# Loads of the next stage issued inside layer norms and preceding blocks, and layer 1's absorbed weights made inside its attention block

## The diff under test

The norm, the router and the experts take a callback for SyncE, and the loads are issued there. The first block of layer 0 loads one pair of context rows instead of four; the second and the head's output weights come in the norm, the third and fourth in the attention block. The tensors of layer 1's attention (context, mask, bias) and feed-forward are allocated ahead of layer 0 and loaded during layer 0's experts. Layer 1's norm loads the weights of the heads, and the attention block makes the absorbed weights: `n_all` ahead of the query units, `m_all` between them. The mask is turned into columns there too, the statistics are spread between the units, and the clearing is told in three steps. The blocks `load_columns`, `masked_columns` and `absorbed_weights` of layer 1 go. The rest of the kernel is unchanged.

```diff
-def layernorm(nc, c, name, src, dst, eps, gamma=None, beta=None, add_to=None, double=False, twice=False):
+def layernorm(nc, c, name, src, dst, eps, gamma=None, beta=None, add_to=None, double=False, twice=False,
+              on_sync=None, on_pool=None):
...
                     pool.tensor_tensor(rstd[:, a:b], var[:, a:b], c["half_neg"][:, a:b], ALU.pow).then_inc(rstd_ready, 1)
+                if on_pool is not None:
+                    on_pool(pool)
+
+            if on_sync is not None:
+                @block.sync
+                def _(sp):
+                    on_sync(sp)
...
+def expert_tensors(space, name, dram, E, HT):
+    return {k: space.sb(f"{name}_{k}", [128, E, HT, 128]) for k in dram}
+
+
+def load_expert(sp, raw, dram, e, w_loaded):
+    for k in dram:
+        sp.dma_start(raw[k][:, e], dram[k][:, e]).then_inc(w_loaded[e], 16)
+
+
 def load_experts(nc, space, name, dram, E, HT, columns=()):
...
-    raw = {k: space.sb(f"{name}_{k}", [128, E, HT, 128]) for k in dram}
+    raw = expert_tensors(space, name, dram, E, HT)
     w_loaded = [space.sem(f"{name}_w_loaded{e}") for e in range(E)]
...
             for e in range(E):
-                for k in dram:
-                    sp.dma_start(raw[k][:, e], dram[k][:, e]).then_inc(w_loaded[e], 16)
+                load_expert(sp, raw, dram, e, w_loaded)
     return raw, w_loaded, columns_loaded
...
+            if spec.get("on_sync") is not None:
+                @block.sync
+                def _(sp):
+                    spec["on_sync"](sp)
+
             @block.gpsimd
...
-def router(nc, c, name, src, spec, gatesT, sel, loaded):
+def router(nc, c, name, src, spec, gatesT, sel, loaded, on_sync=None):
...
                 pool.iota(idx_i[:, :, :], [[0, TT], [1, E]], base=100, channel_multiplier=0).then_inc(made, 1)
+
+            if on_sync is not None:
+                @block.sync
+                def _(sp):
+                    on_sync(sp)
...
-def layer0_ffn(nc, c, i):
+def layer0_ffn(nc, c, i, on_sync):
     with Space(nc) as sp_:
+        E, HT = 8, 4
+        dram = {"w1": i["L0_wg"], "wu": i["L0_wu"], "w2": i["L0_wd"]}
         wr = sp_.sb("L0r_wr", [128, 1, 7])
-        raw, w_loaded, loaded = load_experts(nc, sp_, "L0f", {"w1": i["L0_wg"], "wu": i["L0_wu"], "w2": i["L0_wd"]}, 8, 4,
-                                             [(wr[:, :, :], i["L0_wr"])])
-        layernorm(nc, c, "L0f_ln", c["xT"], c["hT"], 1e-5)
+        raw = expert_tensors(sp_, "L0f", dram, E, HT)
+        loaded, w_loaded = sp_.sem("L0r_loaded"), [sp_.sem(f"L0f_w_loaded{e}") for e in range(E)]
+
+        def first_loads(sp):
+            sp.dma_start(wr[:, :, :], i["L0_wr"]).then_inc(loaded, 16)
+            for e in range(3):
+                load_expert(sp, raw, dram, e, w_loaded)
+
+        def other_loads(sp):
+            for e in range(3, E):
+                load_expert(sp, raw, dram, e, w_loaded)
+
+        layernorm(nc, c, "L0f_ln", c["xT"], c["hT"], 1e-5, on_sync=first_loads)
         gates, sel = sp_.sb("L0f_gates", [71, T], BF16), sp_.sb("L0f_sel", [71, 7, 128], BF16)
-        router(nc, c, "L0r", c["hT"], {"E": 7, "wr": wr, "loads": 1}, gates, sel, loaded)
+        router(nc, c, "L0r", c["hT"], {"E": 7, "wr": wr, "loads": 1}, gates, sel, loaded, on_sync=other_loads)
         split_experts(nc, c, "L0f", c["hT"], {
-            "E": 8, "hid": 4, "func": ACT.Silu, "EG": 7, "gates": gates, "sel": sel, "raw": raw, "w_loaded": w_loaded})
-
-
-def layer1_attention(nc, c, i):
-    layernorm(nc, c, "L1x_ln", c["xT"], c["hT"], 1e-5)
+            "E": E, "hid": HT, "func": ACT.Silu, "EG": 7, "gates": gates, "sel": sel, "raw": raw, "w_loaded": w_loaded,
+            "on_sync": on_sync})
+
+
+def held_attention(nc, space, i):
+
+    return {
+        "ctx": [space.sb(f"L1_ctx{k}", [KP, KT, D]) for k in range(2)],
+        "ctx_loaded": [nc.alloc_semaphore(f"L1_ctx_loaded{k}") for k in range(2)],
+        "mask": space.sb("L1_mask", [128, B * QT], I32),
+        "bias": space.sb("L1_bias", [128, 1]),
+        "loaded": nc.alloc_semaphore("L1_held_loaded")}
+
+
+def load_held(sp, held, i):
+    for k in range(2):
+        sp.dma_start(held["ctx"][k][:, :, :], i["ctx"][k]).then_inc(held["ctx_loaded"][k], 16)
+    sp.dma_start(held["mask"][:, :], i["mask_q"]).then_inc(held["loaded"], 16)
+    sp.dma_start(held["bias"][:, :], i["L1_bout"]).then_inc(held["loaded"], 16)
+
+
+def held_ffn(nc, space, i):
+
+    dram = {"w1": i["L1f_w1"], "w2": i["L1f_w2"]}
+    return {
+        "dram": dram, "raw": expert_tensors(space, "L1f", dram, 1, 4), "w_loaded": [nc.alloc_semaphore("L1f_w_loaded")],
+        "b1": space.sb("L1f_b1", [128, 4]), "b2": space.sb("L1f_b2", [128, 1]),
+        "loaded": nc.alloc_semaphore("L1f_b_loaded")}
+
+
+def load_held_ffn(sp, held, i):
+    load_expert(sp, held["raw"], held["dram"], 0, held["w_loaded"])
+    sp.dma_start(held["b1"][:, :], i["L1f_b1"]).then_inc(held["loaded"], 16)
+    sp.dma_start(held["b2"][:, :], i["L1f_b2"]).then_inc(held["loaded"], 16)
+
+
+def layer1_attention(nc, c, i, held):
     with Space(nc) as sp_:
-        n_all, m_all = sp_.sb("L1_n", [128, H, D]), sp_.sb("L1_m", [128, H, D])
-        cols = sp_.sb("L1_cols", [128, B * QT])
-        bias = sp_.sb("L1_bias", [128, 1])
-        load_columns(nc, "L1b", [(bias, i["L1_bout"])])
-        masked_columns(nc, c, "L1m", i["mask_q"], cols)
-        absorbed_weights(nc, c, "L1w", {k: i[f"L1_{k}"] for k in ("wqT", "wkT", "wvT", "wo")}, 64, -(64 ** -0.5),
-                         n_all, m_all)
+        left, right = sp_.sb("L1_left", [128, H, D]), sp_.sb("L1_right", [128, H, D])
+        w_loaded = [sp_.sem(f"L1_w_loaded{k}") for k in range(2)]
+
+        def weights(sp):
+            for k, (l, r) in enumerate((("wqT", "wkT"), ("wvT", "wo"))):
+                sp.dma_start(left[64 * k:64 * k + 64, :, :], i[f"L1_{l}"]).then_inc(w_loaded[k], 16)
+                sp.dma_start(right[64 * k:64 * k + 64, :, :], i[f"L1_{r}"]).then_inc(w_loaded[k], 16)
+
+        layernorm(nc, c, "L1x_ln", c["xT"], c["hT"], 1e-5, on_sync=weights)
         c["ct_dram"] = nc.dram_tensor("L1_ct", [B, 128, 2, KT * 128], BF16, kind="Internal").ap()
-        heads_attention(nc, c, "L1", i["ctx"], c["hT"], n_all, m_all, bias[:, :], cols, c["ct_dram"])
-
-
-def layer1_ffn(nc, c, i):
-    with Space(nc) as sp_:
-        b1, b2 = sp_.sb("L1f_b1", [128, 4]), sp_.sb("L1f_b2", [128, 1])
-        raw, w_loaded, loaded = load_experts(nc, sp_, "L1f", {"w1": i["L1f_w1"], "w2": i["L1f_w2"]}, 1, 4,
-                                             [(b1[:, :], i["L1f_b1"]), (b2[:, :], i["L1f_b2"])])
-        layernorm(nc, c, "L1f_ln", c["xT"], c["hT"], 1e-5)
-        split_experts(nc, c, "L1f", c["hT"], {"E": 1, "hid": 4, "func": ACT.Relu, "b1": b1, "b2": b2, "raw": raw,
-                                              "w_loaded": w_loaded, "columns": loaded, "loads": 2})
+        heads_attention(nc, c, "L1", i["ctx"], c["hT"], left, right, w_loaded, -(64 ** -0.5), held, c["ct_dram"])
+
+
+def layer1_ffn(nc, c, i, held):
+    layernorm(nc, c, "L1f_ln", c["xT"], c["hT"], 1e-5)
+    split_experts(nc, c, "L1f", c["hT"], {"E": 1, "hid": 4, "func": ACT.Relu, "b1": held["b1"], "b2": held["b2"],
+                                          "raw": held["raw"], "w_loaded": held["w_loaded"], "columns": held["loaded"],
+                                          "loads": 2})
...
+    def load_next(self, sp, n, av_done):
+        wait(sp, av_done, n - self.R + 1)
+        self.load(sp, n)
+
...
             def _(sp):
-                for n in range(R, P):
-                    wait(sp, av_done, n - R + 1)
-                    ring.load(sp, n)
+                for n in range(mode["begun"], P):
+                    ring.load_next(sp, n, av_done)
...
         x_loaded, id_step = [sp_.sem(f"x_loaded{g}") for g in range(4)], sp_.sem("id_step")
-        heads_loaded, mask_loaded, out_loaded = sp_.sem("L0x_w_loaded"), sp_.sem("L0x_m_loaded"), w["out_loaded"]
+        heads_loaded, mask_loaded = sp_.sem("L0x_w_loaded"), sp_.sem("L0x_m_loaded")
         tp_full, tp_free = sp_.sem("x_tp_full"), sp_.sem("x_tp_free")
...
                 sp.dma_start(mask[:, :, :], i["mask_k"]).then_inc(mask_loaded, 16)
-                for n in range(ring.R):
-                    ring.load(sp, n)
-                for k in ("wvT", "wo", "bv", "bo"):
-                    sp.dma_start(w[k][:, :], i[f"L0_{k}"]).then_inc(out_loaded, 16)
+                ring.load(sp, 0)
...
         layer0_begin(nc, c, i, w, ring, factor, q_pad, shift)
-        layernorm(nc, c, "L0x_ln", c["xT"], c["hT"], 1e-5)
+
+        def next_loads(sp):
+            ring.load(sp, 1)
+            for k in ("wvT", "wo", "bv", "bo"):
+                sp.dma_start(w[k][:, :], i[f"L0_{k}"]).then_inc(w["out_loaded"], 16)
+
+        layernorm(nc, c, "L0x_ln", c["xT"], c["hT"], 1e-5, on_sync=next_loads)
...
         paired_head(nc, c, "L0x", ring, q_pad, o_all, {
```

(142 more changed lines are left out.)

## The program it belongs to

```python
def layer0_attention(q, ctx, mask, Wq, bq, Wk, bk, Wv, bv, Wout, bout):   # one head, 8 wide
    q, k, v = q @ Wq + bq, ctx @ Wk + bk, ctx @ Wv + bv
    s = einsum('bqd,bkd->bqk', q, k) / sqrt(128)
    s = (s - mean(s)) / (std(s, ddof=1) + 1e-8) + where(mask, -1e-32, 0)
    return tile(softmax(s) @ v, 16) @ Wout + bout

def layer0_ffn(x, router_w, w_gate, w_up, w_down, shared...):    # 7 routed experts, top 2, and one shared
    e = silu(x @ w_gate[e]) * (x @ w_up[e]) @ w_down[e]          # 128 -> 512 -> 128
    return sum of the two chosen, weighted by the softmax of their logits, + shared

def layer1_attention(x, ctx, mask, Wq, Wkv, Wout, bout):         # 16 heads, 64 wide
    dots = q @ k.T * 64 ** -0.5 - (1 - mask)[:, None, :, None] * 1e6
    return concat_heads(softmax(dots) @ v) @ Wout + bout

def layer1_ffn(x, W1, b1, W2, b2): return relu(x @ W1 + b1) @ W2 + b2

x = x + layer0_attention(norm(x), ctx, ...);  x = x + layer0_ffn(norm(x), ...)
x = x + layer1_attention(norm(x), ctx, ...);  x = x + layer1_ffn(norm(x), ...)
# then layers 2 and 3, each with attention over the same context and a feed-forward
```

## Where the time went without the edit

| | |
|---|---|
| median of 3 runs | 3592.65 us (3586.34 to 3593.73) |
| profiled execution | 3594.13 us, span 3592.4 us |
| TensorE (PE) busy | 3089.1 us, 86% of the span |
| VectorE (DVE) / ScalarE (ACT) / GpSimd (POOL) busy | 64% / 49% / 52% |

### Profiler output for the unedited kernel

How to read it: one execution, slowest core, us unless ns; L and a number is a source line. 1 busy time by engine, 2 the same in 40 slices (tenths; PEclk the granted TensorE clock), 3 DMA queues, 4 the chain that set the end, 5 groups by cost and what they waited for, 6 DMA issues and landing times. The chain is left out here.

```text
span 3592.4 us, 75092 instructions
## 1 busy us (share of the span) xinstructions
PE 3089.1 (86%) x30284; PEld 2146.4 (60%) x30284; DVE 2302.8 (64%) x4272; ACT 1744.5 (49%) x2862; POOL 1864.5 (52%) x1046
## 2 busy tenths in 40 slices
PE   5977995999999999999959996799999983419959
PEld 3654544777777777777738775355555542216634
DVE  3546554777777777777634444699899865633445
ACT  2534332666665666656624543366666651104535
POOL 0003544777777777777632110488788770005316
PEclk9988996999999999999979997699999995559979
DMA  5740005766767666766514663343333310054500
GB/s 96 143 123 1 1 1 108 144 139 132 146 129 139 139 132 138 141 135 141 96 41 179 241 238 148 89 102 94 91 101 91 95 37 6 0 86 87 103 29 11
DMA packets 607381, 367.71 MB, mean 102 GB/s; under 512 B 462933, under 2 KB 566626, under 8 KB 606786
## 3 DMA queue, kind: packets, MB, share of 16 engines
q1 hardware_dynamic: 607042, 362.96, 43.7%
HBM read 174.41 MB, written 75.24 MB: 69 GB/s over the span
## 5 line engine op out<-in xcount | busy, mean ns | idle before, releaser
L1674 POOL TENSOR_TENSOR L_plo<-L_p,L_phi 128x1500 bf16<-128x1500 f32 x224 | 659.1, 2942 | 291.2 <-DVE L_phi L1750 289.8
L1631 ACT COPY L_ptlo<-L_lt 128x1536 bf16<-128x1536 bf16 x224 | 322.1, 1438 | 406.3 <-PE L_lt L1571 406.3
L2020 ACT ACTIVATE L2b_p<-L2b_score 125x448 f32<-125x448 f32 x768 | 378.7, 541 | 276.8 <-PE L2b_score L1933 274.2
L1585 PE MATMUL L_acc<-L_chi,L_pthi 125*128 125x128 bf16 x2688 | 462.1, 219 | 0.0
L1587 PE MATMUL L_acc<-L_chi,L_ptlo 125*128 125x128 bf16 x2688 | 461.4, 219 | 0.0
L1586 PE MATMUL L_acc<-L_clo,L_pthi 125*128 125x128 bf16 x2688 | 461.2, 219 | 0.0
L1739 DVE TENSOR_SCALAR_CACHE_REDUCE L_p<-L_score,L_cols 128x1500 f32<-128x1500 f32 x224 | 395.3, 1765 | 83.0 <-PE L_score L1563 82.8
L1750 DVE CAST L_phi<-L_p 128x1500 bf16<-128x1500 f32 x224 | 297.5, 1328 | 164.1 <-ACT L_p L1625 163.2
L1625 ACT ACTIVATE L_p<-L_p,L_least 128x1500 f32<-128x1500 f32 x224 | 346.5, 1547 | 67.4 <-DVE L_p L1739 63.3
L2063 POOL TENSOR_TENSOR L2b_psum<-L2b_p 125x896 f32<-125x896 f32 x128 | 266.9, 2085 | 134.6 <-ACT L2b_p L2020 132.2
L2091 DVE TENSOR_REDUCE L2b_max<-L2b_m 112x1 f32<-112x1000 f32 x256 | 300.4, 1194 | 26.6 <-PE L2b_m L1914 18.8
(11 more groups left out here) (632 smaller groups left out, 6917.5 us busy)
## 6 DMA issues: line engine op xcount, KB each, us to landing
L2b_kst<-L_keys SPq DMA_DIRECT2D x96, 375.0 KB, 5.6
L_ct<-L_ct SPq DMA_DIRECT2D x32, 768.0 KB, 5.7
L2a_ct<-L_ct SPq DMA_DIRECT2D x32, 768.0 KB, 14.3
L_ctx<-dram_ctx SPq DMA_DIRECT2D x32, 750.0 KB
L_keys<-L2a_kout SPq DMA_DIRECT2D x32, 750.0 KB, 7.6
L_values<-L2a_vout SPq DMA_DIRECT2D x32, 750.0 KB
L2b_vin<-L_values SPq DMA_DIRECT2D x32, 750.0 KB
L0x_ctx<-dram_ctx SPq DMA_DIRECT2D x32, 672.0 KB
```

The source lines that it names most:

```text
L1585: pe.matmul(acc, w_hi[0:KP, t, :], v_hi[0:KP, t, :], start=(t == 0), stop=False)
L1631: act.copy(pt_lo[g % 2][:, :, :], lt_ps[:, 0:KT * 128].rearrange("p (t q) -> p t q", t=KT)).then_inc(lo_read, 1)
L1674: pool.tensor_tensor(p_lo[g % 2][:, :, 0:KP], probs[g % RP][:, :].rearrange("q (t k) -> q t k", t=KT), p_hi[g % 2][:, :, 0:KP], ALU.subtra ...
L2020: act.activation(probs[t % RP][:, half * 2 * GW:(half + 1) * 2 * GW], score_ps[half][0:KP, 0:2 * GW], ACT.Exp).then_inc(exp_done, 1)
```

## On the chip

Faster: a run takes 1.9% less time than it did.

The kernel after takes 3525.93 us (median of 4 runs, 3522.28 to 3526.93) against 3593.19 us for the kernel before (3586.34 to 3593.92): 67.3 us less, ratio 0.9814, 95% interval 0.9801 to 0.9828. The span of the profiled execution fell from 3592.4 to 3523.5 us, by 68.9 us.

The account below looks back on a forecast made before the run. Between stages of layers 0 and 1 the kernel was taken to be bound by TensorE idling while SyncE issues loads in blocks of its own. Savings of 24 + 13 + 29 + 2.5 = 68.5 us gave 3524 us, between 3512 and 3537.

Parts of the forecast that it names:

- The start: Layer 0's first block: 4 of 16 context loads stay, so the norm begins near 12.5 us instead of 36.4, 24 us less.
- Layer 0's feed-forward: Ahead of layer 0's feed-forward norm: ten of 25 loads move under the norm, fifteen under the router; about 13 us go.
- Layer 1's start: Layer 1's attention: waits for bias, mask and weights go, second products between query units; first minimum near 568.8, 29 us less.
- Layer 1's feed-forward: Layer 1's feed-forward loses its four load issues, about 2.5 us with the barrier.
- The way to a slower kernel: The 224 tiles, 1,200 us, lose 7% or more to a worse transfer rhythm: about 3610 us; chance of slower 0.03.

## Afterwards

### Why the prediction was right

The forecast was 3524 us, within 3512 to 3537, and the kernel takes 3525.93 us. The main cause of the gain is that TensorE no longer stands idle between blocks while SyncE issues loads and the next block waits for it: the idle time went from 27.00 to 2.57 us ahead of layer 0's norm, from 15.04 to 2.04 us ahead of its feed-forward's norm and from 19.05 to 0.94 us ahead of layer 1's first product, while its busy time stayed (3089.1 and 3088.9 us).

- **The start, forecast 24 us, measured 24.4.** The step was that the first block ends with its last issue, and that three of four pairs of context rows can be issued later. With all four put back the kernel took 25.3 us more. The four issues that stay took 6.5 us, where 7.3 were forecast. That the attention does not need the other pairs sooner was right: norm and attention took 207.0 us before and after. The forecast counted 1.83 us as the price of an issue. That gave the right sum and is the wrong picture: with the sixteen issues shared between two engines the norm still began at 34.97 us, where 20 to 22 us would have come from halving. The time is that of the data (6.1 MB at the 209 GB/s that moved while they were issued), which the issuing engine waits for. The sum came out all the same because the mean of 1.83 us is the data's time, a sixteenth of it. The Trainium skill says of this, in "DMA: Bandwidth & Descriptors", section "Issuing engines are not separate DMA queues", that loads from several engines run on the same 16 DMA engines, and that issuing from more of them saves only the sequencer's time; the trace agrees, 2.9 us were saved.
- **Layer 0's feed-forward, forecast 13 us, measured 13.2 between the norms and 13.0 in the wait itself.** The step was that 10 of the 25 loads fit under the norm and 15 under the router. Here the issue itself was most of the cost: steps of mostly 0.47 us. Put back into a block, they made the norm wait 15.1 us again and the kernel 9.5 us slower (median of five times, in the trace 13.9 us); on two issuing engines the wait was 12.3 us. No expert waited for its weights in either form, as forecast.
- **Layer 1's start, forecast 29 us, measured 29.4.** The step was that the blocks for bias, mask and weights and the wait in them go, and that the second set of products fits between the query units. The forecast put the first minimum 28.3 us after the start of the attention block (its terms as written add up to 28.0) and it came 28.8 us after the first product; the block began about 0.7 us sooner than assumed, and the two errors nearly cancel. The traces say where the 29.4 us lie. Ahead of the first product it is 18.1 us: from the norm's first transpose to that product it took 29.8 us and takes 11.7. Behind it, up to the first minimum, it is 11.3 us: 40.1 us and now 28.8. The rows of the kernel before:

```profile
528.06 3.14 PE L175 MATMUL L1x_ln_x<-ident,xT 128*128 128x128 f32 x14 [3.21 <-PEq L74]
...
539.73 0.33 SPq L724 DMA_DIRECT2D L_bias<-dram_L_bout  x1
...
545.40 0.54 SPq L1358 DMA_DIRECT2D L1w_wqT<-dram_L_wqT  x1
```

  The two blocks for bias and mask held up the weights by 5.7 us, and the product then came 12.5 us after the first issue of weights, for which it waited for all four. Undone alone, with the weights loaded in the attention block, the cost was 7.1 us, since the first set then waits for two of the four tensors only (7.3 us from their first issue). The other 11 us of the 18.1 were not undone alone; the rows above account for them (5.7 us of blocks, 5.2 us of waiting for four tensors instead of two). Of what lies behind the product, the second set and the statistics in series cost 6.9 us and the clearing behind the first set 6.4 us when undone alone. Together that is 13.3 us, more than the 11.3 us gained there, so the parts can't be added. With the context loaded late the first minimum came 2.2 us later, which did not last. So the larger part of this gain comes from the missing blocks and the early weights, the smaller from what VectorE clears while TensorE makes the first set and from what TensorE multiplies while VectorE serves a unit.
- **Layer 1's feed-forward, forecast 2.5 us, measured 2.2.** With its four loads in a block of their own the norm waited 3.81 us instead of 1.63 us. It shows in this wait alone; the stretch around it is no shorter, as the tiles took 2 us more in the execution that was traced.
- **The way to a slower kernel**, a worse rhythm of the 224 tiles, did not come: from the first minimum to the next norm it took 1214.4 us before and after, 2 us more if the shorter wait at that norm is taken into account.

The four terms measure 69.1 us together against 68.5 us forecast. The medians moved by 67.3 us; the rest is within the spread between executions. The mechanism was right; that the sum agrees within 1 us is in part luck, as stretches without any edit vary by 3 to 5 us from one execution to the next.

### What to carry to other kernels

Where work is a chain of blocks that end together, look in the timeline for stretches in which the next block's first instruction waits for the sequencer of an engine that only issues loads; the length of that wait is what moving the loads under an earlier block gives back, one for one, as long as the host block is longer than the issue and the data is not needed at once. Count issues at what they cost when nothing holds them up (here 0.43 us for a 256 KB weight, 0.59 us for the shortest piece of context) and, if much is asked for at once, at the time of the data; then a second issuing engine gave little here (2.9 of 28.7 us), and loading less ahead of the norm gave 24.4 us. The same edit in the two layers left out was worth another 53.6 us, more than three quarters of what this change brought.

### What the runs showed of the hardware that was not expected

- **An issue can take as long as the data ahead of it.** In the kernel before, the sixteen context issues had a minimum of 0.593 us, a median of 0.840 and a maximum of 4.306 us. Together they took as long as their 6.1 MB at 209 GB/s, and sharing them between two engines hardly shortened it. The line's own view over that block (duration ns min/median/max, first and last start):

```profile
L794 SPq DMA_DIRECT2D L0x_ctx<-dram_ctx x16: 593/840/4306, 4.8 to 30.6; - x16
```

- **TensorE's granted clock at layer 1's start varies between executions.** In the kernel after it is 0.50 (1.2 GHz) for the whole first set of products; with layer 1's feed-forward loads in a block it was 0.67 on average over the same 10 us (0.93 from 500 to 504 us), so at 2.4 GHz in part of it. The norm had run just before in both. There 24 products took 3.41 us instead of 5.46 us, and the first minimum came 38.3 us after the norm's first transpose instead of 40.5 us. Nor is the edit needed for it: of the two kernels with layer 3 changed too, which differ in layer 2 alone (it begins at 1780 us), one took 5.46 us for these products and the other 3.42 us. The stretches of the kernel after, then of the one with the loads in a block:

```profile
500.00:510.00 10.00, 8.28 (x37) 7.61 (x36) 6.92 (x11) 0.00 (x0) 6.68 (x5) 0.50 0.29 54
```

```profile
500.00:510.00 10.00, 8.03 (x45) 7.21 (x44) 8.47 (x17) 0.33 (x1) 6.75 (x5) 0.67 0.28 52
```

- **Small operations on VectorE took longer while GpSimd worked.** The cast of the 128 x 128 identity took 0.18 us in the kernel before, with GpSimd idle, and 0.98 us in the kernel after, with GpSimd at work on a piece of context; with the context loaded late, two operations of 12 elements took 1.50 and 1.56 us instead of 0.17 us. The cause was not tested by a run.

- **Stages that no edit touches differ from run to run.** From layer 3's first norm to its feed-forward's norm, the kernel after and its edits that leave layer 3 alone took either 232.2 to 232.7 us or 234.9 to 235.4 us; layer 0's norm and attention, with the same loads in them, took 204.1 to 209.5 us. Single times of one kernel differ by up to 9 us, so one time can't show a term of a few us; the wait at the place of the edit can.
